# Odd heads: the second key chunk and the values' weights ahead of the queries on ScalarE, the weights' low half ahead of the sums on GpSimd

## What was changed

In odd heads from 3 on, ScalarE takes the high half of the next head's second key chunk, and then the high half of the values' weights, right behind the last transposed probabilities and ahead of the two heads' queries. In head 13 the key chunk already stood there; in the others it stood behind the queries, and the weights behind it. GpSimd takes the low half of the values' weights ahead of the two key sums of head h + 2, where it took it behind them. Nothing is added or taken away.

```diff
@@ ScalarE, odd heads from 3 on
                     probs_hi(h, 1)
                     merge_tiles(h)
                     probs_hi(h, 2)
-                    if h == HEADS - 3:
-                        keys_hi(h + 1, 1)
+                    keys_hi(h + 1, 1)
+                    split_hi(*splits.pop(0))
                     queries_hi(h + 1)
                     queries_hi(h + 2)
-                    if h < HEADS - 3:
-                        keys_hi(h + 1, 1)
                 for n, pair in splits:
                     if (n, pair) != ("q", 2):
                         split_hi(n, pair)
@@ GpSimd
                     if h == 2:
                         first_sum()
                     split_lo(*splits.pop(0))
+                if h >= 3 and h % 2:
+                    split_lo(*splits.pop(0))
                 for c in range(CHUNKS):
                     if h >= -1:
                         add_keys(pool, nc.gpsimd, h + 2, c)
```

## The program it belongs to

```python
h = _layernorm(x) * (1 + ca) + sa
q, k, v = proj(Wq, bq) * scale, proj(Wk, bk), proj(Wv, bv)     # 16 heads of 128
q, k = apply_rotary(pos, q), apply_rotary(pos, k)
sim = where(causal, -max, einsum('bhid,bhjd->bhij', q, k))
out = einsum('bhij,bhjd->bhid', softmax(sim), v)
x = x + ga * (out @ Wo + bo)
h = _layernorm(x) * (1 + cb) + sb
x = x + gb * ffn(h)        # base + shared low-rank + top-2 of 6 low-rank experts
```

## Where the time went without the edit

| | us |
|---|---|
| median of 3 runs | 237.42 |
| lowest and highest run | 236.89, 238.31 |
| the profiled execution's own time | 239.24 |
| its span, slowest core (core 1) | 237.5 |
| spans of all 8 cores | 233.9 to 237.5 |
| TensorE (PE) busy | 221.6 (93%) |
| VectorE (DVE) busy | 172.0 (72%) |
| GpSimd (POOL) busy | 153.1 (64%) |
| ScalarE (ACT) busy | 145.6 (61%) |

### Its profile

One profiled execution on the slowest core, in us unless ns is written; L12 is line 12 of the kernel. 1 busy time (PEld: TensorE's weight loads), 2 busy tenths in 40 slices (PEclk: granted clock), 3 DMA queues, 4 the chain that ended last, 5 costly groups with the idle time before them and its releaser, 6 DMA issues. The chain is left out here.

```text
span 237.5 us, 4058 instructions; the slowest of 8 cores (233.9 to 237.5 us)
## 1 busy us (share of the span) xinstructions
PE 221.6 (93%) x1302; PEld 191.7 (81%) x1302; DVE 172.0 (72%) x345; ACT 145.6 (61%) x309; POOL 153.1 (64%) x141
## 2 busy tenths in 40 slices
PE   7798698989999999999999999999999999969983
PEld 6667586779888988998889889987998899759872
DVE  2597869873889488848884889488848897582573
ACT  5275658563874587458745874687458556952450
POOL 2060455839992699469956999699569846796000
PEclk9979979999999999999999999999999999999999
DMA  4996255536263615451644152415211521110001
GB/s 108 291 250 183 47 150 161 145 94 207 55 141 97 193 44 120 108 152 47 180 131 135 44 155 69 133 44 155 70 44 46 155 69 46 47 44 0 3 1 44
DMA packets 22901, 24.98 MB, mean 105 GB/s; under 512 B 3952, under 2 KB 17760, under 8 KB 22880
## 3 DMA queue, kind: packets, MB, share of 16 engines
q1 hardware_dynamic: 22736, 24.72, 39.1%
q10 hardware_dynamic: 144, 0.00, 0.0%
HBM read 13.96 MB, written 0.26 MB: 60 GB/s over the span
## 5 line engine op out<-in xcount | busy, mean ns | idle before, releaser
L266 POOL TENSOR_TENSOR kT_lo<-turn,kT_hi 128x512 fp32r<-128x512 f32 x30 | 38.6, 1295 | 38.0 <-ACT kT_hi L740 37.6
L261 POOL TENSOR_TENSOR turn<-turn,swapped 128x512 f32<-128x512 f32 x31 | 40.5, 1315 | 10.6 <-DMA swapped<-turn 10.4
L969 DVE SCALAR_TENSOR_TENSOR turn<-work,bk_t,rot_k 128x1024 f32<-128x1024 f32 x32 | 40.9, 1279 | 1.9 <-PE work L434 1.8
L509 PE MATMUL work<-pT_hi,h_tok_hi 128*128 128x512 f32 (+7 forms) x128 | 40.4, 316 | 0.2 <-DVE pT_lo L983 0.2
L509 PE MATMUL work<-pT_hi,h_tok_lo 128*128 128x512 f32 (+7 forms) x128 | 40.3, 315 | 0.0
L509 PE MATMUL work<-pT_lo,h_tok_hi 128*128 128x512 f32 (+7 forms) x128 | 40.2, 314 | 0.0
L719 ACT ACTIVATE probs<-probs,neg_max 128x512 f32<-128x512 f32 (+1 forms) x32 | 29.8, 934 | 15.4 <-DVE neg_max L958 15.4
L958 DVE CUSTOM_DVE_ANT_0 probs<-scores,mask_t 128x512 f32<-128x512 f32 (+1 forms) x32 | 29.6, 955 | 9.1 <-PE scores L465 8.2
L983 DVE TENSOR_TENSOR pT_lo<-turned,pT_hi 128x384 fp32r<-128x384 f32 x47 | 25.9, 552 | 8.0 <-ACT pT_hi L733 8.0
L733 ACT ACTIVATE pT_hi<-turned 128x384 fp32r<-128x384 f32 x47 | 23.0, 490 | 8.7 <-PE turned L491 8.4
L491 PE MATMUL turned<-ident_t,probs 128*128 128x128 f32 x141 | 23.6, 278 | 2.9 <-DVE pT_lo L983 1.9
(11 more groups left out here) (172 smaller groups left out, 511.4 us busy)
## 6 DMA issues: line engine op xcount, KB each, us to landing
swapped<-turn SPq DMA_DIRECT2D x64, 128.0 KB, 2.3
wk_raw<-in_L_attn_Wk SPq DMA_DIRECT2D x8, 256.0 KB, 3.5
wq_raw<-in_L_attn_Wq SPq DMA_DIRECT2D x8, 256.0 KB, 4.5
swapped_q<-turn_q SPq DMA_DIRECT2D x32, 64.0 KB, 2.0
wv_raw<-in_L_attn_Wv SPq DMA_DIRECT2D x8, 256.0 KB, 2.9
wo_raw<-in_L_attn_Wo SPq DMA_DIRECT2D x8, 256.0 KB, 3.1
swapped<-in_x SPq DMA_DIRECT2D x4, 256.0 KB, 5.8
rot_k<-in_rot_k SPq DMA_DIRECT2D x2, 512.0 KB, 9.3
```

Of the source, the lines that this page charges most:

```text
L261: engine.tensor_tensor(k_turned(h % 2, c), k_turned(h % 2, c), swapped[:, h % 2, c, :], ALU.add).then_inc(k_added, 1)
L266: engine.tensor_tensor(kT[1][:, h % 2, at], k_turned(h % 2, c), kT[0][:, h % 2, at], ALU.subtract).then_inc(k_lo, 1)
L509: mm = nc.tensor.matmul(out_ps[:, :, late:to], h_tok[x][:, j, k * P:(k + 1) * P], seen, start=j == GATHER_FIRST[0] and n == 0, stop=j == G ...
L969: nc.vector.scalar_tensor_tensor(out=turn[:, h % 2, c], in0=src, scalar=bk[:, h:h + 1], in1=rot_k[:, :, c * CH:(c + 1) * CH], op0=ALU.add, ...
```

## A guess before measuring

The prediction took TensorE to bound the heads where the change acts. Its terms, 0 us for heads 3 to 11 and 0 us for head 13 and behind, summed to 0 us: 237.3 us expected, within 236.3 to 238.4.

## Measured

New time over old: 1.0085, so slower.

The changed kernel took 240.13 us in the median of 6 runs (239.56 to 244.04), the kernel before 237.74 us in 6 runs on the same chip. The ratio is 1.0085, 95% interval 1.0045 to 1.0125: slower by 2.0 us (0.0085 x 237.74). The run of 244.04 us, in which one core lay 4 us behind all others, counts as slow and is left out of the ratio; the other five have a median of 239.77 us. Profiled, the execution took 239.6 us, its slowest core's span is 237.8 us, and TensorE's busy time is the same (220.8 us against 221.6). VectorE's is not: 185.8 us against 172.0, for the same 345 instructions.

A forecast was written before the change was run, and what follows sets the result against it.

The forecast's parts named there:

- TensorE bounds the odd heads: Heads where the change acts: TensorE sets the time; no odd-head wait ends on keys, sums or the values' weights.
- the two waits behind head 13: TensorE's large waits, on wo_lo and pT_lo, within about 2.4 us in all; the 1.1 us one should stay.
- the moved work fills holes in two engines that do not set the end: Head 5: ScalarE's two 0.6 us instructions fit 2.15 us idle; GpSimd's 5.00 us hole fills, sums about 2 us earlier.
- The queries are not held up: Head 5, ScalarE: two moved instructions of about 0.6 us each fit inside 2.15 us idle ahead of the queries.
- heads 3 to 11 sum to 0: Heads 3 to 11: keys' low half 4 us ahead of TensorE instead of 0.8 us buys nothing; 0 us.
- head 13 sums to 0: Head 13: values' low half, 1.3 us, fits GpSimd's 1.31 us wait; second sum stays at about 198.4; 0 us.
- The strongest way to slower: Head 13: 1.3 us of weights push back both sums, last head's keys and scores later; 238.7 us; chance of slower 0.10.

## Afterwards

### Why the prediction was wrong

The prediction was 237.3 us, within 236.3 to 238.4, no change; the kernel became slower by 0.85% (0.45% to 1.25%), 2.0 us. The main cause: the moved work on GpSimd runs while VectorE makes the queries, and VectorE's adds for them, which read both operands from SBUF, stand until GpSimd lets them in. In head 9 the first add took 3.43 us in place of 0.75, and TensorE waited for what comes behind it.

- **That TensorE bounds the odd heads and no wait there ends on what the change moves: right for the kernel before.** From 60 to 215 us TensorE waited 2.6 us in all: 2.4 us in the two waits behind head 13 that the forecast named, and 0.2 us in head 11, which it left out. From head 3 to head 9 nothing changed, 72.0 us before and after, although the queries came later.
- **That the moved work fills holes in two engines that do not set the end, and so costs nothing: wrong, and this is the step that failed.** The sizes were right: ScalarE's two instructions took 0.6 us each and ended before the queries were there, and GpSimd made the low half of the keys earlier. But GpSimd's hole was the time in which VectorE ran the queries' adds and subtractions, the only operations of its steady state with two SBUF operands. In none of the traces did one of them run beside a GpSimd operation that reads SBUF: alone they took 0.41 to 0.43 us, and each that met such an operation in progress ended at least 0.2 us behind it. The forecast left VectorE out of the sum; its adds took 0.46 us in the mean of 12 before and 1.29 after, its subtractions 0.47 and 0.86. "The queries are not held up" was true of ScalarE's own order and false of VectorE.
- **That heads 3 to 11 sum to 0: wrong by 1.6 us, in head 9 and head 10.** GpSimd enters head 9 late, since at the end of head 8 its program has three scalings of weights that were loaded late. The hole of before had absorbed that: it was 5.00 us in head 5 and 2.58 us in head 9. With the hole filled, GpSimd's instructions ran one behind the other without a pause, VectorE's first add took 3.43 us, the maximum of head 10's scores came 2.0 us later, and TensorE waited 1.4 us for the exponential behind it: head 9 to head 11 took 25.3 us in place of 23.7. With the three scalings moved behind the last pair of heads, and all else as changed, it took 23.6 to 23.7 us on every core, and the kernel 0.9988 of the time before (0.9951 to 1.0025). In the kernel before, two idle GpSimd additions in that hole, which read SBUF, made the add 3.2 us long and 26.0 to 26.3 us of the same 23.7; six idle fills of about the same length, which read nothing, left it at 23.8 on seven of eight cores.
- **The granted clock.** On three of eight cores TensorE's clock fell to half, 1.2 GHz, after the wait, and they took 26.9 to 27.1 us, another 1.6 or so. With the scalings moved no core had the wait and none had the fall. One of the three is an extreme of the same cause: its add took 5.92 us, and TensorE stood for 1.5 us already at head 10's first score matmul, until its queries were there (149.29 + 0.42, the matmul at 149.81).
- **That head 13 sums to 0: wrong by 0.8 us.** The forecast looked at GpSimd's key sums, and they nearly stayed: the second one ended 2.37 us after head 14's first score matmul (199.41 - 197.04), 2.20 us before (199.79 - 197.59). The timelines show the loss coming over VectorE again. Its second add took 1.50 us in place of 0.41, and the maximum of head 14's scores started 2.58 us after that matmul in place of 1.66. ScalarE's last key chunk, behind the exponential, and GpSimd's low half of it were late, and TensorE waited 0.6 us for that and 0.2 us for the high half. With GpSimd's part undone and ScalarE's kept, that add took 0.41 us on all cores, and head 13 to the end 49.8 to 49.9 us, as before, against 50.7 to 50.8.
- **The strongest way to slower was right in its place and wrong in its road.** It had the key sums of head 13 pushed back and the last head's keys late. These keys were late, but by way of VectorE, with the sums moved by 0.17 us. It left out head 9, the larger loss, and the time it gave, 238.7 us, was too low.
- **A small gain was missed.** Head 11 to head 13 took 23.6 us in place of 24.0. Before, the 0.2 us wait in head 11 ended, by the times, when the low half of the output weights was done (161.90 + 1.29, the matmul at 163.30; the profile names no releaser); GpSimd, earlier after the change, has it done before TensorE asks (159.08 + 1.29, the matmul at 162.83).

The sum of the stages is 1.6 - 0.4 + 0.8 = 2.0 us without a fall of the clock. It agrees with the measured 2.0 us (1.1 to 3.0 by the interval). How far that is luck stays open: with the fall a core loses about 1.6 us more, and how often such a core is the slowest of a run was not measured. The two parts of the change do not act alike: ScalarE's part alone, with GpSimd's order as before, came to 1.0023 of the time before (0.9988 to 1.0057), since the second sum's wait for its data then leaves VectorE a pause.

The Trainium skill, "SBUF — State Buffer", section "Who interferes with whom", says that a VectorE instruction with two SBUF inputs contends with a GpSimd instruction that reads SBUF and not with one that only writes it. The trace agrees: 3.21 us beside the additions, 0.42 us beside the fills.

### What to carry to other kernels

A hole in an engine that is off the critical path is not free when another engine uses something the two share. Before filling a hole of GpSimd with work that reads SBUF, look at which VectorE instructions with two SBUF operands run in it, and cost them up to the end of the GpSimd instructions beside them. Look at the stage where the filled engine arrives latest, since a hole is also the slack that absorbs a delay from elsewhere.

### What the runs showed of the hardware

- VectorE's 128x256 add with two SBUF operands took 0.41 to 0.43 us while GpSimd stood idle, 0.42 beside GpSimd fills, 0.6 to 1.5 us where it got in behind the GpSimd operation in progress, and 3.21, 3.43 and 5.92 us where it stood through a row of them. The profile shows that time as busy and not as waiting. Operations with a PSUM operand kept theirs: 1,280 and 1,279 ns for the keys' rotation.
- GpSimd pays as well: its 1.29 us subtraction took 1.47 where VectorE had got in ahead of it.
- VectorE does not always get in where one GpSimd instruction ends and the next begins. In head 5, where GpSimd had just waited 1.76 us for ScalarE, it got in at the next such border. In head 9, where GpSimd came with work in arrears, it did not at two borders in a row on seven cores, and on one core not at four, until GpSimd stood idle. What decides it was not tested.
- In the changed kernel seven of the eight cores had the same wait of 1.4 us at head 10 and one a wait of 1.5 us. The clock fell on that one and on two of the seven, so the length of the wait alone does not decide it here. With ScalarE's part alone three cores had a wait of 1.4 us, and it fell on one.
